# Gates computed as four rows and spread by DMA, and the late down weights sent from ScalarE's queue

**Profiler page.** The page is one execution under the profiler, slowest core; times in us unless marked ns, Lnnn a source line. Parts: engine busy times, 40 slices in busy tenths (PEclk is TensorE's granted clock), DMA queues, the critical chain, the costliest instruction groups (busy, mean ns, idle before and its releaser), DMA issues.

```text
span 444.5 us, 8777 instructions
## 1 busy us (share of the span) xinstructions
PE 416.9 (94%) x2461; PEld 367.0 (83%) x2461; DVE 281.9 (63%) x1025; ACT 253.5 (57%) x716; POOL 284.0 (64%) x240
## 2 busy tenths in 40 slices
PE   4798969999999999999999999999979999999995
PEld 3587858899989898989898888778869999999872
DVE  3666765455866677756677567854766666666337
ACT  2547747677777767687676853545564444444211
POOL 1484676847767659878788975571746666666700
PEclk9999989999999999999999999999998999999999
DMA  7693099999940000100100324995695778776583
GB/s 242 223 337 108 11 342 345 338 338 341 336 137 26 1 24 14 36 28 16 38 1 27 100 84 149 317 292 174 100 183 102 124 125 165 120 124 97 66 274 111
DMA packets 53241, 66.84 MB, mean 150 GB/s; under 512 B 3532, under 2 KB 43340, under 8 KB 53196
## 3 DMA queue, kind: packets, MB, share of 16 engines
q1 hardware_dynamic: 44572, 54.56, 41.1%
q0 software_dynamic: 8624, 11.74, 15.2%
HBM read 29.62 MB, written 36.67 MB: 149 GB/s over the span
## 4 chain that ended last, share of the span: by engine, by line
PE 59%; DVE 12%; ACT 8%; issue 8%; DMA 7%; POOL 5%; POOLq 0%; SPq 0%; DVEq 0%; ACTq 0%
PE bank L769 9%; PE bank L794 8%; PE bank L662 7%; PE bank L564 6%; DMA sums<-out_of,ids 5%; PE bank L730 4%; PE bank L631 3%; PE bank L745 3%; PE bank L620 3%; PE bank L605 3%; PE bank L645 2%; ACT probs L1067 2%; PE bank L755 2%; PE bank L781 2%; POOL probs L1814 2%
## 5 line engine op out<-in xcount | busy, mean ns | idle before, releaser
L1855 POOL DMA_INDIRECT sums<-out_of,ids x47 | 74.3, 1581 | 40.7 <-DVE chosen_coef L1558 23.7
L1814 POOL TENSOR_TENSOR probs<-probs,rsum 128x768 f32<-128x768 f32 x32 | 47.1, 1473 | 35.9 <-DVE rsum L1360 35.7
L662 PE MATMUL bank<-wo,oT 128*128 128x256 f32 x256 | 60.8, 380 | 0.0
L769 PE MATMUL bank<-w_all,xT 128*128 x282 | 57.4, 339 | 3.3 <-DVE xT L1563 2.8
L1792 POOL TENSOR_TENSOR work<-work,sinT 128x512 f32<-128x512 f32 x32 | 41.4, 1293 | 21.8 <-DVE w_all L1326 5.3
L662 PEld LDWEIGHTS bank<-wo,oT 128*128 128x128 f32 x256 | 46.6, 190 | 5.5
L564 PE MATMUL bank<-hT,wq 128*128 128x256 f32 x360 | 50.4, 290 | 0.2 <-DVE work L1334 0.2
L794 PE MATMUL bank<-w_all,aT 88*128 x188 | 49.2, 384 | 0.0
L769 PEld LDWEIGHTS bank<-w_all,xT 128*128 128x128 f32 x282 | 44.8, 190 | 4.5 <-issue 4.2
L564 PEld LDWEIGHTS bank<-hT,wq 128*128 128x128 f32 x360 | 45.7, 193 | 1.6 <-issue 1.0
L1797 POOL TENSOR_TENSOR qT<-work 128x512 f32<-128x512 f32 x32 | 43.5, 1361 | 2.5
(11 more groups left out here) (219 smaller groups left out, 945.7 us busy)
## 6 DMA issues: line engine op xcount, KB each, us to landing
x_rows<-blank SPq DMA_DIRECT2D x4, 4968.0 KB, 37.0
x_of_tile<-x_rows SPq DMA_DIRECT2D x47, 138.0 KB
sums<-blank SPq DMA_DIRECT2D x3, 1152.0 KB, 8.0
summed<-sums SPq DMA_DIRECT2D x6, 512.0 KB, 6.4
raw<-gate_up_dram SPq DMA_DIRECT2D x5, 512.0 KB, 15.9
staged<-gate_up_dram SPq DMA_DIRECT2D x5, 512.0 KB, 10.3
raw<-wq_dram SPq DMA_DIRECT2D x4, 512.0 KB, 6.3
wo<-wo_dram SPq DMA_DIRECT2D x4, 512.0 KB, 8.5
```

Source lines behind the costliest of these rows:

```text
L662: mm = nc.tensor.matmul(y_ps[:, t, :], oT[:, j, t * P:(t + 1) * P], wo[:, 2 * p + j, :], start=(p == 0 and j == 0 and t == 0), stop=(p == ...
L769: mm = nc.tensor.matmul(gu_ps[t % 2], xT[:, t % 2, xsel, kc, :], w_gu[:, e, ws, kc, :, :].rearrange("p e g n -> p (e g) n"), start=(k == 0 ...
L1814: nc.gpsimd.tensor_tensor(e, e, by, ALU.mult).then_inc(norm_ok, 1)
L1855: nc.gpsimd.indirect_dma_start(sums_d[t % SUMS][:, :], bass.IndirectOffsetOnAxis(ids[:, t % IDS:t % IDS + 1], 0), out_of[:, t % 4, :], Non ...
```

**Starting point.**

| | before |
|---|---|
| time, median of 3 | 447.62 us (447.5 to 448.06) |
| profiled execution | 446.37 us, span 444.5 us |
| TensorE busy | 416.9 us, 94% of the span |
| VectorE, ScalarE, GpSimd busy | 281.9, 253.5, 284.0 us |
| TensorE busy in 50 to 60, 60 to 70, 70 to 80 us | 8.80, 7.66, 10.00 us of 10 |
| TensorE busy in 310 to 320, 320 to 330, 330 to 340 us | 10.00, 8.44, 8.22 us of 10 |
| granted clock in 60 to 70 and in 330 to 340 us | 0.83 of full speed in each |
| TensorE waits for GpSimd's scaled probabilities near 63 us | 2.3 us, once |
| GpSimd waits for VectorE's statistics, up to 57.4 us | 3.8 us, once |

**Computes.**

```python
mod = (_silu(L0_c) @ L0_wmod).reshape(4, 6, 1, 256)
sa, ca, ga, sb, cb, gb = (mod[:, n] for n in range(6))
ga = (2 * (ga >= 0) - 1) * jnp.maximum(jnp.abs(ga), 0.25)
gb = (2 * (gb >= 0) - 1) * jnp.maximum(jnp.abs(gb), 0.25)
h = _layernorm(x) * (1 + ca) + sa
x = x + ga * attention(h, Wq, Wk, Wv, Wo)          # x: 4 x 256 x 256
h = _layernorm(x) * (1 + cb) + sb
x = x + gb * (shared_expert(h) + sum over the 4 chosen experts e of p_e * expert_e(h))
```

**Modification.** The two gates are computed by two products with the batch in the partitions (4 rows of 512), clamped there by VectorE in unit 3 of batch 0 instead of as columns in unit 0, written to DRAM and read back by a transfer to all 128 partitions, ahead of the zeroing in the same queue. GpSimd's waits in the setup are changed: the one for the clamp moves from unit 0 to unit 3, and the one for the statistics ahead of the rope in unit 2 goes. Late in the kernel, the last group of down weights (six experts) becomes two groups of three, issued by ScalarE after tile 7 instead of by SyncE ahead of its row load of tile 12, and one weight piece is split in tile 7 instead of tile 6.

```diff
...
                 at(inner, "above_rows", [P, 2048], F32)
-                ones = at(inner, "ones", [P, P], F32)
                 gw = at(inner, "gw", [P, 2, KC, GW], F32R)
...
                 ce = at(inner, "ce", [P, 3, KC, BATCH], F32)
-                gate_cols = at(inner, "gate_cols", [P, BATCH, 2, KC], F32)
-                gate_sign = at(inner, "gate_sign", [P, BATCH, 2, KC], F32)
                 causal = at(inner, "causal", [P, 2, P], BF16)
...
         x_rows = nc.dram_tensor("x_rows", (BLOCKS * P, ROW), F32).ap()
+        gates_d = nc.dram_tensor("gates", (BATCH, 2, HID), F32).ap()
         sums_d = [nc.dram_tensor(f"sums{i}", (REGION + P, HID), F32).ap() for i in range(SUMS)]
...
         y_ps = bank[7][:, :].rearrange("p (t n) -> p t n", t=NT)
-        mod_ps = [bank[6][:, 0:16].rearrange("p (j k b) -> p j k b", j=2, k=KC),
-                  bank[7][:, 0:32].rearrange("p (j k b) -> p j k b", j=4, k=KC)]
+        mod_ps = [bank[6 + n][:, 0:16].rearrange("p (j k b) -> p j k b", j=2, k=KC) for n in range(2)]
+        gates_ps = misc[0:BATCH, :]
+        gates = ybuf[0:BATCH, :, :].rearrange("p t n -> p (t n)")
+        gate_work = ga[0:BATCH, :, :].rearrange("p (k t) n -> p k (t n)", k=2)
         y2_ps = [bank[4 + b][:, :].rearrange("p (t n) -> p t n", t=NT) for b in range(BATCH)]
...
         in_wo = [sem(f"in_wo{i}") for i in range(4)]
-        c_step, mod_cols, cols_out, gates_step, diag_ok, mod_rows, rows_out = (sem(n) for n in (
-            "c_step", "mod_cols", "cols_out", "gates_step", "diag_ok", "mod_rows", "rows_out"))
+        c_step, mod_cols, cols_out, gates_step, gates_sent, gates_in = (sem(n) for n in (
+            "c_step", "mod_cols", "cols_out", "gates_step", "gates_sent", "gates_in"))
+        rows_out = sem("rows_out")
         consts, half_ok = sem("consts"), sem("half_ok")
...
         sdn_in = sem("sdn_in")
-        down_in = [sem(f"down_in{j}") for j in range(4)]
+        down_in = [sem(f"down_in{j}") for j in range(5)]
         staged_in = [sem(f"staged_in{j}") for j in range(STAGED)]
...
         EXPERT_PIECES = ((0, 2), (2, 2), (4, 1), (5, 2), (7, 2), (9, 2), (11, 2), (13, 2), (15, 2), (17, 2), (19, 2), (21, 1))
-        DOWN_GROUPS = ((0, 3), (3, 6), (6, 10), (10, 16))
+        DOWN_GROUPS = ((0, 3), (3, 6), (6, 10), (10, 13), (13, 16))
         IN_ATTENTION, IN_SHARED = 3, 2
...
         OVER_STAGED, OVER_SHARED = EXPERTS_AT + 4, EXPERTS_AT + 6
-        DOWN_AFTER = 11
-        IN_TILE = (1, 3, 5, 6, 8, 10, 12)
+        DOWN_AFTER = 7
+        IN_TILE = (1, 3, 5, 7, 8, 10, 12)
 
...
             return min(max(UNITS * b + p - first_unit + 1, 0), parts_until(SHARED_AT - 1))
+
+        down_rows = down_d.rearrange("c p n -> (c p) n")
+
+        def down_at(j):
+            first, end = DOWN_GROUPS[j]
+            return w_all[0:HALF_INNER, first:end, W_GU:W_EXPERT].bitcast(F32)
+
+        def down_of(j):
+            first, end = DOWN_GROUPS[j]
+            return down_rows[first * INNER:end * INNER, :].rearrange("(e r k) n -> r e (k n)", k=2, r=HALF_INNER)
 
...
                 sp.dma_start(wo[:, 4 * r:4 * r + 4, :], wo_v[:, 4 * r:4 * r + 4, :]).then_inc(in_wo[r], 16)
-            down_rows = down_d.rearrange("c p n -> (c p) n")
 
...
             def load_down(j):
-                first, end = DOWN_GROUPS[j]
-                sp.dma_start(w_all[0:HALF_INNER, first:end, W_GU:W_EXPERT].bitcast(F32),
-                             down_rows[first * INNER:end * INNER, :].rearrange("(e r k) n -> r e (k n)", k=2, r=HALF_INNER)).then_inc(down_in[j], 16)
+                sp.dma_start(down_at(j), down_of(j)).then_inc(down_in[j], 16)
 
...
             load_down(0)
+            sp.wait_ge(gates_step, 4)
+            sp.dma_start(gates_d.rearrange("b f n -> b (f n)"), gates).then_inc(gates_sent, 16)
+            sp.wait_ge(gates_sent, 16)
+            for f, rows in enumerate((ga, gb)):
+                sp.dma_start(rows[:, :, :], gates_d[:, f, :].unsqueeze(0).to_broadcast([P, BATCH, HID])).then_inc(gates_in, 16)
             sp.wait_ge(blank_ok, 2)
...
                     sp.dma_start(x_of_tile[:, t % X_RING, :], x_rows[bass.ds(start, P), :]).then_inc(x_in[t % X_RING], 16)
-                    if t == DOWN_AFTER:
-                        wait_split(sp, OVER_STAGED)
-                        sp.wait_ge(down_ok, EARLY)
-                        for b in LATE_BATCHES:
-                            sp.wait_ge(shared_in[b], 16)
-                        load_down(3)
                     if t == LATE_LOAD:
...
 
-            def modulation(part, fields, at_row):
-
-                for j, field in enumerate(fields, at_row):
+            def modulation(part, fields):
+
+                for j, field in enumerate(fields):
                     for ko in range(KC):
...
 
-            def gate_rows(b):
-
-                pe.wait_ge(diag_ok, b + 1)
-                nc.tensor.matmul(misc[:, :], ones[:, :], ybuf[:, :, :].rearrange("p t n -> p (t n)"), start=True, stop=True).then_inc(mod_rows, 1)
+            def gate_rows():
+
+                of_gates = wmod_rest[:, :, :].rearrange("p c (f n) -> p c f n", n=HID)[:, :, 0:4:3, :]
+                for c in range(KC):
+                    mm = nc.tensor.matmul(gates_ps, ce[:, 2, c, :], of_gates[:, c], start=(c == 0), stop=(c == KC - 1))
+                mm.then_inc(mod_cols, 1)
 
...
             pe.wait_ge(c_step, 4)
-            modulation(0, (0, 1), 0)
+            modulation(0, (0, 1))
             pe.wait_ge(in_ident, 16)
...
             pe.wait_ge(in_mod_rest, 16)
-            modulation(1, (3, 4), 0)
-            modulation(1, (2, 5), 2)
+            modulation(1, (3, 4))
 
...
                     prob_transposes(b, p)
-                    if first and p in (2, 4, 6):
-                        pe.wait_ge(k_cos, 2 + p // 2)
-                        if p == 4:
-                            norm_transposes(norm1(1))
-                        else:
-                            gate_rows({2: 0, 6: 2}[p])
+                    if first and p == 2:
+                        pe.wait_ge(k_cos, 3)
+                        gate_rows()
+                    if first and p == 4:
+                        pe.wait_ge(k_cos, 4)
+                        norm_transposes(norm1(1))
                     if not first:
...
                             elif first:
-                                pe.wait_ge(rows_out, {3: 1, 5: 2, 7: 4}[p])
+                                pe.wait_ge(*{3: (rows_out, 1), 5: (h_ok, norm1(1) + 1), 7: (k_cos, 5)}[p])
                             else:
...
                     times_v(b, p)
-                    if first:
-                        if p == 4:
-                            pe.wait_ge(h_ok, norm1(1) + 1)
-                            gate_rows(1)
-                        if p == 6:
-                            pe.wait_ge(rows_out, 3)
-                            gate_rows(3)
-
                     if not first:
...
 
-            def rows_copy(b):
-                act.wait_ge(mod_rows, b + 1)
-                nc.scalar.activation(ga[:, b, :], misc[:, 0:HID], ACT.Copy)
-                nc.scalar.activation(gb[:, b, :], misc[:, HID:2 * HID], ACT.Copy).then_inc(rows_out, 1)
+            def rows_copy():
+                act.wait_ge(mod_cols, 3)
+                nc.scalar.activation(gates, gates_ps, ACT.Copy).then_inc(rows_out, 1)
 
...
                         router_exps(b - 1)
-                    if first and p in (2, 6):
-                        rows_copy({2: 0, 6: 2}[p])
+                    if first and p == 2:
+                        rows_copy()
                     if not last and p == 4:
...
                     o_split(b, p)
-                    if first and p in (4, 6):
-                        rows_copy({4: 1, 6: 3}[p])
 
...
                     split_hi(piece)
+                if i == DOWN_AFTER:
+                    wait_split(act, OVER_STAGED)
+                    act.wait_ge(down_ok, EARLY)
+                    for b in LATE_BATCHES:
+                        act.wait_ge(shared_in[b], 16)
+                    for j in (3, 4):
+                        nc.scalar.dma_start(down_at(j), down_of(j)).then_inc(down_in[j], 16)
             for s in range(EARLY, STEPS):
...
 
+            def second_modulation():
+
+                dve.wait_ge(mod_cols, 2)
+                for j in range(2):
+                    i = nc.vector.tensor_scalar(modc[:, 2 + j], mod_ps[1][:, j], float(j), None, ALU.add)
+                i.then_inc(cols_out, 1)
+
             def clamp_gates():
 
-                dve.wait_ge(mod_cols, 3)
-                for j in range(2):
-                    nc.vector.tensor_scalar(modc[:, 2 + j], mod_ps[1][:, j], float(j), None, ALU.add)
-                nc.vector.tensor_copy(gate_cols[:, :, :, :], mod_ps[1][:, 2:4].rearrange("p j k b -> p b j k")).then_inc(cols_out, 1)
-                g, sign = gate_cols[:, :, :, :], gate_sign[:, :, :, :]
-                dve.wait_ge(cols_out, 2)
```

(32 more changed lines are left out.)

**Predicted.** The vector engines' chain was taken to bound batch 0 up to about 66 us, TensorE from there and in expert tiles. 1.7 + 0.5 + 1 + 1.6 - 0.5 = 4.3 us off 447.6 gave 443.3 us, range 440.5 to 446.5.

**After the run.** Change in run time: -1.0%.

The changed kernel took 441.0 us (median of 6 executions, 440.16 to 443.13), the kernel before 447.09 us in the same comparison. The ratio is 0.9898 with a 95% interval of 0.9861 to 0.9935, that is 4.6 us less (2.9 to 6.2); the two medians lie 6.1 us apart, near the upper end of that interval. The forecast was 443.3 us, 4.3 us less.

What follows compares the result with a forecast made beforehand.

Steps and rivals of the forecast that it cites:

- Work taken off TensorE: Batch 0, gate products: four rows, 3.4 us in all, become two products of an estimated 1.7 us, so 1.7 us go.
- Less work in the second modulation: Second modulation in batch 0: being smaller, it may give another 0.5 us.
- The earlier chain between VectorE and GpSimd: Batch 0, units 3 to 5: GpSimd's 2.6 us wait goes, the later clamp gives half back: 1 us net won.
- The late zeroing: Zeroing behind the gates starts 13 us later, ends near 142 us; ScalarE's token-row eviction wants it near 141: 0.5 us lost.
- The weight piece: Expert tiles: a tile between two pieces removes ScalarE's 2.29 us wait and TensorE's 1.56 us behind it: 1.6 us won.
- The down weights on ScalarE's queue: Expert tiles: down weights leaving the row loads' queue may help a little; no size in the sum.

**Why the prediction was right, and where its steps were wrong.**

The kernel became 4.6 us faster, and the forecast said 4.3. The main causes are two, and they add up within their intervals. Computing the gates as four rows, alone, made the kernel 2.7 us faster (ratio 0.9939, interval 0.9899 to 0.998); the late part alone, one weight piece split a tile later and the last down weights sent in two groups by ScalarE, made it 2.3 us faster (0.9949, 0.9916 to 0.9982). But the sum came out by steps of which several were off and cancelled, so its closeness is in part luck. In the trace 2.24 us are won by the end of batch 0 (attention of the first batch, in eight units), and 0.64 of them stand there before any work that the change touches but one memset. The steps below are judged by the starts of VectorE's maxima, with which the softmax of each unit begins, and by the copies of the tiles' outputs.

- **Work taken off TensorE, forecast 1.7 us: about 0.7 us reached the end of batch 0.** Four products of 0.86 us went and one pair of 1.82 us came, so the work was sized well. The old products of unit 6 were worth their time: the stretch from unit 7 to batch 1 takes 7.88 us before and 6.18 after, and with two such products put back it takes 7.89 us. But the new pair in unit 2, where one old product went, takes 1.0 us of the lead (2.22 us at unit 3, 1.19 at unit 4). And the old product of unit 4 was worth nothing, since TensorE now has a gap of 1.94 us where it stood.
- **Less work in the second modulation, forecast 0.5 us: mis-sized, it was 0.8 us, and 0.5 us came with it that the forecast had not priced.** The products for two of the four fields went, and from the maxima of unit 0 to those of unit 1 the changed kernel takes 0.82 us less. The copy and four operations of the old clamp went too, from 39.67 to 40.61 us directly ahead of the maxima of unit 2, and there it takes 0.51 us less. The forecast priced the clamp's new place and forgot what its old place had cost.
- **The earlier chain between VectorE and GpSimd, forecast 1 us net: this step failed.** The idea was that a wait of GpSimd for VectorE's statistics goes, and that the later clamp gives half of that back. The first half held: GpSimd's power starts 3.8 us earlier, the scaled probabilities of unit 4 3.45 us earlier, and TensorE's wait of 2.3 us for them is gone. But the clamp took 2.75 us instead of 2, with nothing queued behind it that TensorE could do, and the maxima of unit 5 came 0.85 us later than before. The prediction took TensorE as busy without a gap from 66 us on; in the changed kernel it waited 1.33 us up to 66.88 us and 1.94 us up to 70.15 us. Its idle time from 58 to 74 us is 3.47 us before and 3.54 after, and the low clock costs an estimated 1.7 us in both. From unit 4 to unit 7 the lead fell from 1.19 to 0.54 us, although an old product of TensorE had gone from there. With the clamp cut to one of its 512 columns, batch 1 started 3 us earlier and the clock stayed at 1.00 in that stretch. So the freed wait paid for the clamp and no more.
- **The late zeroing, forecast 0.5 us lost: nothing was lost.** The transfer was sized well, 12.6 us later and ending in 142 to 144 us against a forecast of 142. What failed is the reading of the code: the eviction at 142.39 us is that of batch 0, and ScalarE's wait for the zeroing stands at the eviction of batch 1, at 201 us. The first scatter that needs it starts at 172.9 us. There are almost 30 us of slack.
- **The weight piece, forecast 1.6 us: held at its place, and whether it lasts without the new transfers is open.** The output of tile 5 came 1.51 us earlier against that of tile 4; with this alone changed it was 1.69 us. The reason held too: ScalarE may split this piece only once VectorE has split the last of the staged ones, which had its turn just one tile before, and it waited 2.29 us for that in the middle of its work for the next tile. With this alone changed the kernel took 1.9 us less by the ratio (0.9957, 0.9921 to 0.9993) and 0.4 us less by the medians, and in its one trace the 47 tiles took as long as before (108.97 us from the first output to the last, 109.01 before), since tiles 7 to 12 lost the gain again.
- **The down weights on ScalarE's queue, "may help a little": open.** A transfer into the sums takes 7.7 to 7.9 us behind the weights in both kernels, against a median of 3.8, and the next tiles wait for it. The new transfers moved this stall to later tiles: from tile 7 to 9 the outputs take 7.07 to 9.18 us in the three traces with the old transfer and 4.65 to 4.68 us in the five with the new ones. From tile 7 to 12 the whole change lost 2.82 us and the old transfer under the same gates 2.77 us, so no net gain is shown for the queue. Together with the later piece the tiles from the first output to the last take 105.25 to 107.66 us, against 108.34 to 109.01 us in the three kernels that lack one or both. What holds the transfer was not tried.
- **The clock was not in the sum.** It moves between executions by as much as the steps: the kernels with the old gates have medians of 0.986 to 0.988 of full speed, those with the new ones 0.993 to 0.996, and 0.999 with three products put back. A straight line through the times and clocks of the executions, an estimate, puts 3.3 to 3.6 us on each 0.01 of mean clock. At equal clock it leaves 1.1 us for the gate part alone (standard error 0.4) and 1.5 us for the late part alone (0.4). So about half of the gate part's gain goes along with a higher clock, and no run separates what the shorter work brings from what the clock does. One place of it is seen: from 26 to 34 us, in and behind the second modulation, two of the three profiled kernels with the old gates ran at 0.64 to 0.68 and then 0.50 to 0.51 of full speed and came 3 us late to unit 2, while the third and all five with the new gates, whose modulation has half the products, had 1.00. Whether the shorter modulation prevents this dip is not shown; with one profile of each kernel it can be chance.

**What to carry to other kernels.**

When an operation is moved off one chain, look what stands behind its new place: the few rows of a small tile still cost their full time if the next item of the engine's list is the one that everybody waits for. A gap in TensorE can cost twice, as idle time and as a low clock behind it, so its price is to be read from the length of the same products behind it as well. And when a transfer is delayed, find the first instruction that has the wait in its list, not the first one that touches the tensor.

**What the runs showed of the hardware that was not expected.**

- One product that nobody reads kept the clock up. In the changed kernel TensorE idled for 1.33 and 1.94 us around unit 4, and then ran at 0.61 of full speed in 70 to 74 us, a mix of 1.2 and 2.4 GHz. With one product of 0.86 us in the second gap and two more in unit 6, the clock stayed at 1.00 and all four executions had a mean clock of 0.999 or 1.0. The three products together did not lengthen the kernel (440.65 against 441.0 us), though the first tile came 1.2 us later in the trace. With the two of unit 6 alone the dip was there again (0.57). The Trainium skill, "TensorE: Matmul & The Clock Gate", section "What's actually happening", says that the array is throttled by default and that activity releases it. The three traces agree: 0.61 and 0.57 behind the gap left empty, 1.00 with the product in it.
- The clamp's operations with two inputs take as long on 4 partitions as on 128: 0.68 us for 4x512, and 0.68 us for the 128x512 multiply that applies the gates. For the same 2,048 numbers the clamp took 0.75 us as 128x16 (39.86 to 40.61 us, before) and 2.75 us as 4x512.
- VectorE and GpSimd slow each other down. With GpSimd's wait for the clamp gone from unit 0, its rope ran beside VectorE's split of the q weights, and both took longer than the 1.22 us and 1.27 us of before. The kernel before has such a pair too, from 18.80 us on, with 1.79 and 2.13 us. Timeline of the two engines after:

```profile
36.92 1.80 DVE L1317 TENSOR_TENSOR wq<-raw,wq 128x1024 fp32r<-128x1024 f32 x1 [0.39 <-ACT wq L1012]
37.71 2.14 POOL L1807 TENSOR_TENSOR qT<-work 128x512 f32<-128x512 f32 x1
```

The Trainium skill, "SBUF — State Buffer", section "SBUF: two separate sides", says that the two engines share one pair of ports, held by one of them for a whole instruction. Both durations fit with an operation that waits for the other's end: GpSimd's starts at 37.71 us, VectorE's ends at 38.72, and another 1.28 us would be 40.0 against a measured end of 39.85. The lines alone don't show the lock.
